# Another order of the instructions in the tail of a fused decoder layer, and one latent-key block per unit

**Trace summary.** How to read it: one execution, slowest core, us unless ns; L and a number is a source line. 1 busy time by engine, 2 the same in 40 slices (tenths; PEclk the granted TensorE clock), 3 DMA queues, 4 the chain that set the end, 5 groups by cost and what they waited for, 6 DMA issues and landing times.

```text
span 284.1 us, 8144 instructions
## 1 busy us (share of the span) xinstructions
PE 274.4 (97%) x3404; PEld 242.5 (85%) x3404; DVE 152.3 (54%) x315; ACT 150.2 (53%) x306; POOL 93.5 (33%) x114
## 2 busy tenths in 40 slices
PE   8899999999999999999999999999999989999992
PEld 4688999889999988999998899998898757889992
DVE  3668677411155441115554011555798999466684
ACT  3583677640267754036775403636569956753343
POOL 7514335610126621022662002412314675521112
PEclk9999999999999999999999999999999999999999
DMA  7823900350000171000024100200000000000012
GB/s 230 231 51 112 332 4 3 131 188 15 0 2 2 33 268 21 14 0 2 2 67 159 23 12 1 76 2 0 5 1 2 2 2 2 2 1 2 0 40 92
DMA packets 9459, 15.17 MB, mean 53 GB/s; under 512 B 3600, under 2 KB 6416, under 8 KB 9424
## 3 DMA queue, kind: packets, MB, share of 16 engines
q1 hardware_dynamic: 9280, 14.53, 15.9%
q10 hardware_dynamic: 144, 0.13, 0.1%
HBM read 12.82 MB, written 0.92 MB: 48 GB/s over the span
## 4 chain that ended last, share of the span: by engine, by line
PE 92%; ACT 2%; DMA 2%; DVE 1%; issue 1%; SPq 0%; POOL 0%; POOLq 0%
PE b_qk L1146 30%; PE b_vo L1146 30%; PE b_st L1220 5%; PE b_z L1237 5%; PE b_st L1146 3%; PE b_st L1204 2%; PE b_z L1459 2%; DMA xraw<-xT 2%; PE b_qk L1417 2%; PE b_z L1253 2%; PE b_st L1428 1%; PE b_vo L1446 1%; PE b_vo L1385 1%; PE b_z L1146 1%; PE b_vo L1488 1%; PE b_qk L1411 1%
## 5 line engine op out<-in xcount | busy, mean ns | idle before, releaser
L511 ACT COPY qkT<-b_qk 128x448 f32<-128x448 f32 x64 | 33.9, 532 | 57.3 <-PE b_qk L1146 55.1
L394 POOL TENSOR_TENSOR w_l<-raw,w_h 128x256 fp32r<-128x256 f32 (+1 forms) x43 | 41.2, 975 | 49.5 <-ACT w_h L497 49.5
L1146 PE MATMUL b_qk<-xt_h,w_h 128*128 128x448 f32 x120 | 44.4, 370 | 0.0
L1146 PE MATMUL b_qk<-xt_l,w_h 128*128 128x448 f32 x120 | 43.6, 363 | 0.0
L1146 PE MATMUL b_qk<-xt_h,w_l 128*128 128x448 f32 x120 | 43.5, 363 | 0.0
L387 POOL TENSOR_TENSOR probs<-probs,rinv 120x448 f32<-120x448 f32 x16 | 15.1, 942 | 60.9 <-DVE rinv L831 60.9
L820 DVE TENSOR_TENSOR probs<-b_st,mask 120x448 f32<-120x448 f32 x16 | 10.0, 624 | 45.5 <-PE b_st L1220 45.5
L850 DVE TENSOR_TENSOR acc<-b_vo,acc 128x512 f32<-128x512 f32 (+1 forms) x16 | 10.0, 625 | 44.4 <-PE b_vo L1146 44.4
L1146 PE MATMUL b_vo<-w_h,z_h 128*128 128x256 f32 x112 | 31.6, 283 | 0.0
L1146 PE MATMUL b_vo<-w_h,z_l 128*128 128x256 f32 x112 | 31.3, 280 | 0.0
L1146 PE MATMUL b_vo<-w_l,z_h 128*128 128x256 f32 x112 | 31.3, 280 | 0.0
(11 more groups left out here) (181 smaller groups left out, 601.1 us busy)
## 6 DMA issues: line engine op xcount, KB each, us to landing
raw<-weights SPq DMA_DIRECT2D x17, 512.0 KB, 4.2
v<-v SPq DMA_DIRECT2D x56, 16.0 KB
acc<-x SPq DMA_DIRECT2D x1, 896.0 KB, 8.0
raw<-weights SPq DMA_DIRECT2D x2, 384.0 KB, 8.0
out<-acc SPq DMA_DIRECT2D x3, 256.0 KB, 2.2
ctx_raw<-ctxT SPq DMA_DIRECT2D x2, 238.0 KB, 8.0
xraw<-xT SPq DMA_DIRECT2D x2, 224.0 KB, 3.2
xraw<-xT SPq DMA_DIRECT2D x1, 448.0 KB, 5.7
```

Source lines behind the costliest of these rows:

```text
L394: pool.tensor_tensor(cols(w_l), cols(raw), cols(w_h).bitcast(F32), ALU.subtract).then_inc(w_lo[m], 1)
L511: act.copy(dst[:, (n // 2) * HALF:(n // 2 + 1) * HALF], b_qk[n % 2][:, 0:HALF]).then_inc(qk_evac, 1)
L1146: last = pe.matmul(out_, a, b, start=(start and n == 0), stop=(stop and n == len(steps) - 1), **kw)
```

**Old kernel.**

- time, median of 3 runs: 285.68 us (285.43 to 286.5)
- profiled execution, its own time: 285.91 us
- its span, first to last instruction: 284.1 us
- TensorE matmul busy: 274.4 us, 97% of the span
- TensorE weight load busy: 242.5 us, 85%
- VectorE / ScalarE / GpSimd busy: 54% / 53% / 33%
- granted TensorE clock: full in all 40 slices
- chain that ended last: TensorE 92%, ScalarE 2%, DMA 2%, VectorE 1%

**Task.**

```python
def attn(x, W_Q, W_K, W_V, W_O):
    q, k, v = (einsum('bsd,hed->bhse', x, W) for W in (W_Q, W_K, W_V))
    p = softmax(where(causal, -1e9, einsum('bhse,bhme->bhsm', q, k) / sqrt(128)))
    return einsum('bhse,hde->bsd', einsum('bhsm,bhme->bhse', p, v), W_O)

def xattn(q, latent, Wq, Wkv, Wout):          # 16 heads of 16, latent of 64
    qp = q @ Wq.T
    k, v = split(latent @ Wkv.T, 2, axis=-1)
    ...                                        # causal softmax attention per head
    return out @ Wout.T

def ffn(x, U, V, W1, b1, W2, b2):              # 8 experts of rank 64
    alpha = softmax(relu(x @ W1 + b1) @ W2 + b2)
    return einsum('bsk,bskd->bsd', alpha, einsum('kdr,bskr->bskd', U, einsum('krd,bsd->bskr', V, x)))

x = layernorm(x + attn(x, ...))
x = layernorm(x + xattn(x, ctx, ...))
x = layernorm(x + ffn(x, ...))
```

**Modification.**

`ctx_uses` gives one block of latent keys to each unit of the first group, where unit 0 had two and unit 3 none; the wait for the last expansion moves from the start of the second group into `values` of that group. From the last units of the first attention on, the same calls stand in another order on all four compute engines. Nothing is computed that was not computed before, and every tile keeps its buffer.

```diff
 
 def ctx_uses(i):
 
-    return (range(0, 2), range(2, 3), range(3, 4), range(0))[i]
+    return range(i, i + 1)
 
 def pads(t):
 
...
         pool.tensor_tensor(rows, rows, rinv2[0:ROWS, p % 2, :].unsqueeze(2).broadcast_to([ROWS, XH, S]),
                            ALU.mult).then_inc(pn2_ready, 1)
 
-    split_lo(K_, w1_cols, NG * G + 1)
     inverse_deviation(2)
     norm2(0)
     inverse_deviation(3)
     norm2(1)
+    split_lo(K_, w1_cols, NG * G + 1)
+    split_lo(O_, half(O_, 0), NG * 2 + 1)
     norm2(2)
     split_lo(V_, half(V_, 0), NG * 2 + 1)
     split_lo(V_, half(V_, 1), NG * 2 + 2)
...
     inverse_deviation(4)
     norm2(5)
     norm2(6)
-    split_lo(O_, half(O_, 0), NG * 2 + 1)
     inverse_deviation(5)
     norm2(7)
+    inverse_deviation(6)
     split_lo(O_, half(O_, 1), NG * 2 + 2)
-    inverse_deviation(6)
     inverse_deviation(7)
     inverse_deviation(8)
     inverse_deviation(9)
...
     evac_qk(last + 3, 3)
     evac_xT(0, x1_low)
     evac_xT(1, x1_low)
-    split_hi(K_, w1_cols, w_landed(K_, NG))
     evac_pT(last + 2)
     evac_q2(0)
     exp(last + 3)
...
     evac_z_hi_unit(last + 3, 3)
     exp2(0)
     place_values(0)
+    split_hi(K_, w1_cols, w_landed(K_, NG))
     act.wait_ge(q2_ready, 2)
     split_hi(V_, half(V_, 0), w_landed(V_, NG))
     split_hi(V_, half(V_, 1), w_landed(V_, NG))
...
     evac_pT2(0)
     evac_q2(2)
     evac_xT(3, x1)
+    place_values(4)
+    act.wait_ge(o_ready, NG * 4)
+    split_hi(O_, half(O_, 0), w_landed(O_, NG))
+    exp2(2)
     evac_z2(0)
-    place_values(4)
-    exp2(2)
+    evac_q2(3)
     place_values(5)
-    evac_q2(3)
+    split_hi(O_, half(O_, 1), w_landed(O_, NG))
+    evac_pT2(1)
     exp2(3)
-    evac_pT2(1)
     place_values(6)
     evac_z2(1)
+    evac_pT2(2)
     place_values(7)
-    evac_pT2(2)
+    evac_z2(2)
     exp2(4)
-    evac_z2(2)
+    exp2(5)
     evac_pT2(3)
-    exp2(5)
     evac_z2(3)
     evac_pT2(4)
     normalize(4)
-    exp2(6)
     evac_z2(4)
     evac_xT(4, x2)
-    evac_pT2(5)
-    act.wait_ge(o_ready, NG * 4)
-    split_hi(O_, half(O_, 0), w_landed(O_, NG))
+    exp2(6)
+    exp2(7)
     act.wait_ge(d_small, 48)
     relu(0)
+    evac_pT2(5)
     evac_z2(5)
     evac_pT2(6)
-    exp2(7)
     normalize(5)
     evac_z2(6)
     logits_exp(0)
-    split_hi(O_, half(O_, 1), w_landed(O_, NG))
+    evac_pT2(7)
     evac_xT(5, x2)
-    evac_pT2(7)
+    evac_z2(7)
     relu(1)
+    normalize(6)
     evac_avT(0)
-    evac_z2(7)
-    normalize(6)
     logits_exp(1)
+    evac_xT(6, x2)
     evac_avT(1)
-    evac_xT(6, x2)
+    normalize(7)
     relu(2)
-    normalize(7)
     evac_avT(2)
+    evac_avT(3)
     logits_exp(2)
     evac_xT(7, x2)
-    evac_avT(3)
     relu(3)
     evac_avT(4)
     logits_exp(3)
     evac_avT(5)
+    evac_avT(6)
     normalize(8)
-    evac_avT(6)
     normalize(9)
     normalize(10)
 
...
     sums2(3)
     recip2(3)
     max2(5)
+    sub2(5)
     sums2(4)
     recip2(4)
-    sub2(5)
     second_sums(0)
     second_moments(0)
     max2(6)
     sub2(6)
     sums2(5)
     recip2(5)
+    max2(7)
+    evac_xT(4, x2)
+    sub2(7)
     sums2(6)
     recip2(6)
-    evac_xT(4, x2)
-    max2(7)
-    sub2(7)
     second_sums(1)
     second_moments(1)
+    sums2(7)
+    recip2(7)
     add_bias(0)
-    sums2(7)
     center_logits(0)
-    recip2(7)
+    expert_shares(0)
     evac_xT(5, x2)
-    expert_shares(0)
     weigh(0)
     second_sums(2)
     second_moments(2)
...
     add_bias(1)
     center_logits(1)
     evac_avT(0)
+    second_sums(3)
+    second_moments(3)
+    evac_xT(6, x2)
     expert_shares(1)
     weigh(2)
-    evac_xT(6, x2)
-    second_sums(3)
     evac_avT(1)
     weigh(3)
-    second_moments(3)
     add_bias(2)
     center_logits(2)
+    evac_avT(2)
+    add_experts(0)
+    expert_shares(2)
+    weigh(4)
     evac_xT(7, x2)
-    expert_shares(2)
-    add_experts(0)
-    evac_avT(2)
     evac_avT(3)
-    weigh(4)
+    weigh(5)
     third_moments(0)
+    add_experts(1)
     add_bias(3)
     center_logits(3)
-    weigh(5)
     evac_avT(4)
-    add_experts(1)
     expert_shares(3)
     weigh(6)
     evac_avT(5)
...
         if g == 0:
             pe.wait_ge(pad_hi, 1)
             pe.wait_ge(pad_lo, 1)
+        elif g == 1:
+            pe.wait_ge(keys_spread, 4 * HG)
         for j in range(VT):
             if j >= 2:
                 pe.wait_ge(v_evac, g * VT + j - 1)
...
         mm.then_inc(values_ready, 1)
 
     group(0, first=True)
-    pe.wait_ge(keys_spread, 4 * HG)
     for g in range(1, LAST):
         group(g)
 
...
     project_part(2, 0)
     scores2(1)
     project_part(2, 1)
+    project_part(3, 0)
     latent_values(1)
-    project_part(3, 0)
     latent_values(2)
     project_part(3, 1)
+    scores2(2)
+    transpose_x(2)
     latent_values(3)
+    transposes2(0)
     latent_values(4)
-    transpose_x(2)
-    scores2(2)
-    transposes2(0)
     queries(2)
     transpose_x(3)
     pv2(0)
...
     transposes2(1)
     scores2(4)
     latent_values(6)
+    latent_values(7)
     pv2(1)
-    latent_values(7)
     transposes2(2)
     scores2(5)
     pv2(2)
...
     out2(4, 1)
     transposes2(5)
     hidden(0)
-    pv2(5)
-    transposes2(6)
     pe.wait_ge(sub2_done, PAIRS)
     pe.wait_ge(w_lo[V_], 2 * NG + 2)
     ranks(0)
     pe.wait_ge(d_small, 48)
     logits(0)
+    pv2(5)
+    transposes2(6)
+    ranks(1)
     pv2(6)
-    ranks(1)
+    transposes2(7)
     transpose_x(5)
     out2(6, 2)
-    transposes2(7)
+    pv2(7)
     hidden(1)
+    ranks(2)
+    logits(1)
     transpose_av(0)
-    pv2(7)
-    ranks(2)
+    out2(7, 3)
     pe.wait_ge(z2_evac, PAIRS)
     transpose_av(1)
-    logits(1)
+    transpose_x(6)
     ranks(3)
-    transpose_x(6)
-    out2(7, 3)
     pe.wait_ge(t2_evac, PAIRS)
     pe.wait_ge(w_lo[O_], 2 * NG + 2)
     experts(0)
...
     transpose_av(3)
     transpose_x(7)
     ranks(4)
+    experts(2)
     ranks(5)
     hidden(3)
-    experts(2)
+    experts(3)
+    transpose_av(4)
     logits(3)
-    transpose_av(4)
-    experts(3)
     transpose_av(5)
     ranks(6)
     experts(4)
```

**After the run.** About level: a run takes 0.25% less time than it did.

The changed kernel takes 285.16 us (median of 22 runs, 284.5 to 286.35) where the kernel before, in as many runs beside it, takes 285.71 us. The ratio is 0.9975, 95% interval 0.9965 to 0.9986: 0.7 us faster (0.4 to 1.0 us, from the ratio times 285.71).

A forecast was written before the change was run, and what follows sets the result against it. TensorE was taken to bound the kernel nearly everywhere, so only its waits could be won. -0.44 from the latent keys and +0.2 from the tail made about -0.24 us: 285.4 us, range 284.1 to 286.7.

The forecast's parts named there:

- +0.2 from the tail: Tail's reordered calls: casts' 1.26 us less the exponential's 0.95 is 0.3 us later, minus a little a moved placing hides: +0.2.
- The step on moving the second block out of unit 0: Unit 0's latent keys: first matmul starts 0.64 us after the one before, not 0.20; one unit later wins 0.44 us.
- no wait from the last expansion: VectorE's expansion of the last keys moves to unit 3, ahead of the next group's values; no wait expected there.
- The step on the first output projection of the second attention: ScalarE's row before it: probabilities' eviction 0.91, pair 4's exponential 0.95, z2's eviction 0.34; moving the exponential wins 0.95 us.
- The casts were priced at 1.26 us: ScalarE's two expert-weight casts, 0.63 us each, come ahead of the second attention's output projection: 1.26 us together.
- The rest of the tail has hardly a wait to win: 0: Tail apart from the output projection and pair 4's transposes, eviction and product: hardly a wait to win, 0 us.

**Why the prediction was nearly right, and where its steps were not.**

Forecast was 285.4 us, -0.44 from the latent keys and +0.2 from the tail, most likely within 0.5%. Measured were 285.16 us and a ratio of 0.9975 (0.9965 to 0.9986). The way and the range were right, but 0.7 us were won (0.4 to 1.0) where 0.24 was forecast. In the traces the latent keys give 0.54 us, or 0.68 between the two profiles of before and after, and what lies between that and 0.7 is within the interval; the tail costs 0.02 at the last product instead of 0.2. That the forecast of the tail came within 0.2 us is luck: three of its steps were wrong, and their errors nearly cancel, as told below. "The tail" here is all from the scores of the last unit of the first attention on, and times in it are counted from their start.

**The main cause: the second block of latent keys no longer waits in unit 0.** A unit is one head of the first attention, and units 0 to 3 are the first group; each block is two products of TensorE. With one block per unit alone the kernel took 0.9981 of the time before (0.9965 to 0.9997), about 0.5 us less; with the new tail alone 0.9997 (0.998 to 1.0015). In the traces the stretch of the latent keys, from their first product to unit 3's products with the values, is 30.28 or 30.29 us long with one block per unit, in all four kernels that were built so. With two blocks in unit 0 it is 30.82 in two kernels and 30.96 in the kernel before, whose unit 3 ran at a slower pace in its profile. The mechanism was the predicted one: before, the second block's first product started 0.64 us after the product ahead of it instead of 0.20, since its bank still held values that ScalarE was evicting.

**The term was put too small.** The step on moving the second block out of unit 0 counted only that wait, 0.44 us. The whole block in unit 0 cost 0.94 us (7.62 us to that unit's products with the values instead of 6.68): the wait, and 0.51 for the two products, the first of which took 0.31 to the next one after the stop instead of 0.20. In unit 3 the block costs 0.40, for the first full product behind the small ones takes 0.31 there with the block or without it. So 0.54 is won. The prediction took the block itself to cost the same in both places, and left out the slow restart, 0.10 us.

**That VectorE would not mind was right, and it is what makes the place right.** The prediction expected no wait from the last expansion. None came: the stretch from unit 3 to the last unit's scores is 143.85 us, 143.84 before. But to leave unit 0 is not enough. With one block in units 0 and 1, two in unit 2 and none in unit 3, the wait in unit 0 was gone and the time was the same as before within the noise, ratio 0.9997 (0.9987 to 1.0008). Two expansions of 2.4 us in a row held VectorE to 45.93 us, its late mask held ScalarE, and a weight load of unit 3 waited 0.44 us for ScalarE's eviction, which cost TensorE 0.33 us. Another 0.18 us of that profile is a slower pace of the products in units 2 and 3, whose cause is open.

**The exponential was priced wrongly, by all of it.** The step on the first output projection of the second attention took the eviction of the probabilities, the exponential of pair 4 and the eviction of z2 for one row in which each counts, and gave the move of the exponential 0.95 us. With that move alone the output projection started at 31.69 us, as in the kernel before: ScalarE then idled 0.72 us, because the eviction of z2 waits for pair 2's products, and the exponential had filled just that gap. The trace of the kernel before shows it already. The products of pair 2 run from 227.92 to 228.5 us, and the exponential beside them from 227.76 to 228.7:

```profile
227.92 0.60 PE L1446 MATMUL b_vo<-v 120*32 120x56 f32 x32
```

The Trainium skill, page "PSUM — Partial Sum Buffer", section "Engine vs sequencer instructions", says that ScalarE's, VectorE's and GpSimd's queues are strictly first in, first out. The trace agrees: with the exponential alone moved, VectorE stood idle for 0.72 us at the sums of pair 4 while the subtraction that pair 6's scores waited for (0.70 us) stood behind them. Pair 4's transposes came 0.75 us later and the last product 0.83. The new order changes VectorE's list as well, with that subtraction ahead of the sums, and there no such wait is seen.

**The casts were priced at 1.26 us and cost 0.23.** The new order puts two casts of the expert weights ahead of that projection. With them, and GpSimd's first low half of the same weights, back at their old places the projection started 0.23 us earlier. Two large errors of opposite sign, 0.95 won and 1.26 lost, made +0.2 where 0.29 was measured at the projection; that the two numbers are near is luck. With the casts back nothing of the 0.23 was left at pair 4's transposes: 36.24 us behind the last unit's scores, 36.20 with the casts early, 35.84 in the kernel before. There GpSimd's normalization of pair 4 ends last. By the rows it is late because of the moved exponential: that ends at 32.77 us instead of 31.40, and VectorE's sums of pair 4 begin at 33.01 instead of 31.71. They follow its end about as closely as before (0.24 us against 0.31), so that VectorE now does the subtraction of pair 5 ahead of them adds nothing here; with the casts back they begin 0.50 us behind it. No run tried the two apart.

**"The rest of the tail has hardly a wait to win: 0" missed 0.34 us, which were won without a wait that the profile names.** Behind pair 4's transposes the new order gives all of its loss back. In the chains of the two traces the stretch from the hidden layer's first block to the first expert output is 18.28 us before and 17.96 after. The difference is in the blocks of six full products of the experts' first factor (`ranks`): token blocks 0 and 2 take 1.59 and 1.60 us before, where small products stand ahead of them, and 1.40 and 1.39 after, where full ones do; block 3 goes from 1.51 to 1.40; against that, two groups of transposes got 0.14 and 0.05 longer. When one such group of small products was put back ahead of block 2, it took 1.60 us again; the last product came 0.37 us later in all, 0.14 of it from an output projection that then met the eviction that it needs. The Trainium skill, page "TensorEngine Tiling (Array Packing)", section "Key Properties", says that changing the tiling mode drains TensorE. The rows agree with that, but no run here separates the mode from the shape or from the waits on semaphores that stand at the same places. Small products are not needed for a slow restart: in unit 0 of the kernel before, a full product (128*128 weights) that started late behind another full one, after 0.64 us instead of 0.20, took 0.31 us to the next one, and in unit 3 of the kernel with two blocks in unit 2 it was 0.30 after a gap of 0.43.

**The profiled span misleads here.** It fell by 1.4 us, and 0.81 of that lies ahead of the first key product, where an input transfer landed earlier in one execution. In the eight profiles of this study the first key product starts anywhere between 21.70 and 22.62 us, whatever the variant.

**What to carry to other kernels.**

When a fixed order is bound by one engine to 97%, look for the product that waits for a bank's eviction, and move it to where the bank is long free; then check that what it feeds (here an expansion of 2.45 us per block) doesn't come twice in a row on another engine. Before a long operation between two evictions is priced in full, ask whether the second eviction could have started without it: compare the end of the product that feeds it. And on a busy engine without visible waits, a block of full products that follows full ones instead of small ones was still 0.2 us shorter here.

**What the runs showed of the hardware.**

- Behind a full product (128*128 weights) that follows small ones (weights of 56*64 or 120*32) the next product starts later: after 0.35 us instead of 0.23 with 512 columns, after 0.31 instead of 0.20 with 448, while the profile shows TensorE busy. A block of six of them takes 1.60 us behind small products and 1.40 behind full ones. The same 0.31 and 0.30 us stand behind a full product that starts after a stop, with no small product near.
- Products of one shape do not always follow at the same pace: 0.206 instead of 0.200 us through unit 3 in the profile of before, 0.13 us in all, and 0.203 to 0.206 through units 2 and 3 of the kernel with two blocks in unit 2, at a granted clock of 1.00 in these stretches.
